# A vision tower on one core: early routing with one coded one-hot product, and attention projections as three half-precision products

## The chip, the cores and the metric

The kernel runs on one core of one Trainium2 chip. The metric is the device time of one execution in microseconds (us).

## The reference

Sixteen images of 256x256 pass a three-level Haar wavelet stage whose bands are weighted (`_L0_tok_ref`), a splat attention with 16 centers, and then, for each image with its rows as 256 tokens of 256 numbers, the last layer, cut here to its core:

```python
h = _layernorm(x, ln1_g, ln1_b)
q = (h @ Wq).reshape(Bb, Ss, H, Dh)          # k, v alike; H = 16, Dh = 16
attn = softmax(einsum("bqhd,bkhd->bhqk", q, k) / sqrt(Dh))
x = x + einsum("bhqk,bkhd->bqhd", attn, v).reshape(Bb, Ss, Dd) @ Wo
m = _layernorm(x, ln2_g, ln2_b)
xt = m.reshape(-1, Dd)                       # 4096 tokens
wts, idx = top_k(softmax(xt @ Wg), 2)        # 8 experts, two per token
wts = wts / sum(wts)
h1 = gelu(einsum("td,edf->etf", xt, W1) + b1)    # F = 1024
ye = einsum("etf,efd->etd", h1, W2) + b2
return x + sum(wts * ye[idx])
```

## The kernel before

Every engine has its program written out by hand; the order of the work is the order of these lists, and semaphores (`Count`, `Chain`) join them.

A prologue does the wavelet stage for all images. Then rounds follow, one per image, in which several images are in work at different depths (`image_round` of each engine). In round i, PE does `second_scores(i, s)` and `first_scores(i + 1, s)` for eight slots s in turn, with one other piece of work between two of them. The first scores give row maxima (DVE, L1349), the second ones the probabilities (ACT's exponential, L886). `second_scores(i, s)` waits for the probabilities of slot s - 1, `first_scores(i + 1, s)` for the maximum of slot s - 1. The pieces between that matter here, in PE's order: `values(i)` after the third second scores (L1858), `attention_input(i + 2)` (turning, L1783), `project_k(i + 2)` after the fifth first scores and `project_q(i + 2)` after the sixth second scores (both L1836). All three projections are float32 products of 128x128 weights with 128x256 inputs; each float32 product is two instructions in the trace, so a projection is eight.

The turned input `hhT` of these projections is written by ACT from `px` (`turned_input`, L853, two instructions), ahead of `front_tokens` (L814) and of the probabilities of slot 4. The high and low halves of k and q (L863, L868 on ACT, L1341, L1345 on DVE) go to SP, which copies them into the stacks that the scores read. POOL splits expert weights into halves (L650, L655), applies the second norm's gain and bias to the tokens (`expert_inputs`, L628 to L633) and loads the projection weights in the prologue; DVE copies the columns of Wq and Wk into head order there (`head_columns`, L1220). SP stores token rows and loads expert weights, the last eight parts by `load_last`; ACT and DVE split these parts (`last_high`, L1091; `last_low`, L1509).

After the last image's router logits have been read (`img_done_act`, `img_done_pe`), the routing runs once for all 32 token tiles. DVE prepares index tables (L1532 to L1540), finds the best two experts of each token (`choose`, L1544 to L1554), the weights of the two (L1558 to L1560, with ACT's exponential), and from two sums on PE (L2142, L2143) each token's rank within its expert, the tiles per expert and the position of each token and choice (L1564 to L1598). Nearly every step waits for the one before (`rstep`). Then a loop of four turns with two halves makes, for eight tile columns at a time, one-hots of the position's low part (L1608) and high part (L1609) on DVE; ACT and POOL multiply the second by the token's number (L1120, L710), and PE sums the products (L2151) into a table of slots. DVE decodes it into `src_idx` and `dst_idx` (L1614 to L1623), and the expert phase starts: POOL gathers rows, SP turns them, PE multiplies (L2167, L2177).

## Time and profile before

| | us |
|---|---|
| median of 3 runs | 1078.91 |
| lowest, highest | 1073.04, 1079.08 |
| the profiled execution | 1079.45 |
| its span in the trace | 1077.6 |

The span is the time from the first to the last instruction of the profiled execution. Times in rows are microseconds from the span's start. "[0.56 <-PE px L1783]" behind a row is the engine's idle time before it and what ended it. "x8" counts merged instructions; their time is that of all. The granted clock is the share of TensorE's full speed.

### The profile page before, as it was taken

Reading aid. Unit: us, or ns where it says so; the run is one execution under the profiler, and the core shown is the slowest. Engines: PE = TensorE matmul, PEld = TensorE weight load, DVE = VectorE, ACT = ScalarE, POOL = GpSimd, SP = SyncE. Lnnn points to the kernel's source line nnn. Section 1 sums busy time; section 2 is a strip of 40 time slices with the busy share of each in tenths; the row PEclk is TensorE's granted clock in tenths of the full one; section 3 lists DMA queues with packets and bytes.
Section 4 is the critical chain, followed back from the end, with each engine's and each line's share of the span. In section 5 each row is a group of like instructions: output and inputs, shape, how many; then the busy total and the mean of one; then the engine's idle time right before and its main releaser. Section 6 shows DMA issues by size and latency. Waiting matters only on the chain.

```text
span 1077.6 us, 24425 instructions
## 1 busy us (share of the span) xinstructions
PE 953.4 (88%) x7603; PEld 691.5 (64%) x7604; DVE 700.3 (65%) x1816; ACT 498.9 (46%) x1017; POOL 521.3 (48%) x612
## 2 busy tenths in 40 slices
PE   6989999999999999998773239999999999999994
PEld 5767555555555555555442228888888888888883
DVE  6987667777788878888736825464546464645462
ACT  3668655666666666766651113232322222222220
POOL 6011002456555555555564334555555555565643
PEclk9989988888899989999875559999999999999997
DMA  8001112333333323333344023343434423444430
GB/s 252 4 2 50 41 41 73 97 100 89 91 98 94 97 78 93 101 101 111 95 129 61 0 49 64 71 71 72 70 65 71 73 58 64 73 73 72 72 54 5
DMA packets 118305, 80.22 MB, mean 74 GB/s; under 512 B 64576, under 2 KB 110944, under 8 KB 118112
## 3 DMA queue, kind: packets, MB, share of 16 engines
q1 hardware_dynamic: 96656, 53.88, 18.2%
q0 software_dynamic: 20240, 24.77, 14.3%
q10 hardware_dynamic: 1344, 0.74, 0.3%
q8 instruction: 36, 0.59, 0.2%
q14 instruction: 29, 0.24, 0.1%
HBM read 35.00 MB, written 22.84 MB: 54 GB/s over the span
## 4 chain that ended last, share of the span: by engine, by line
PE 73%; DVE 15%; issue 5%; ACT 2%; DMA 2%; POOL 1%; SPq 1%; POOLq 0%; DVEq 0%; ACTq 0%
PE acc L2177 20%; PE big L2167 18%; PE big L1865 6%; PE acc L1924 5%; DVE work L1349 4%; PE py L1858 4%; PE py L1836 3%; PE py L1936 2%; PE acc L1836 2%; PE px L1806 2%; DVE work L1233 2%; PE px L1814 1%; PE px L1798 1%; PE big L1752 1%; PE big L1759 1%
## 5 line engine op out<-in xcount | busy, mean ns | idle before, releaser
L1130 ACT ACTIVATE work<-big,work 128x256 f32<-128x256 f32 x312 | 122.1, 476 | 286.1 <-DVE work L1637 264.9
L2167 PE MATMUL big<-work,expert_w 128*128 128x256 f16 x1872 | 212.6, 274 | 12.6 <-DMA work<-work 12.1
L2177 PE MATMUL acc<-expert_w,work 128*128 x1872 | 213.6, 274 | 10.1 <-DVE work L1637 8.6
L1349 DVE TENSOR_REDUCE work<-big 128x4 f32<-128x1024 f32 x128 | 155.7, 1216 | 82.5 <-PE big L1865 82.4
L2177 PEld LDWEIGHTS acc<-expert_w,work 128*128 128x128 f16 x1872 | 180.8, 98 | 42.4 <-issue 20.0
L2167 PEld LDWEIGHTS big<-work,expert_w 128*128 x1872 | 183.9, 98 | 35.2 <-issue 13.2
L728 POOL DMA_INDIRECT out<-work,sidx x78 | 142.8, 1831 | 48.5 <-POOL sidx L725 33.6
L1657 DVE SCALAR_TENSOR_TENSOR work<-acc,work 128x256 f32<-128x256 f32 x78 | 34.2, 480 | 182.8 <-PE acc L2177 182.8
L1865 PE MATMUL big<-work 64*128 64x256 f16 x1024 | 105.6, 293 | 17.6 <-DVE work L1349 12.7
L719 POOL DMA_INDIRECT work<-m_rows,gidx x78 | 78.7, 1008 | 44.9 <-POOL gidx L716 33.0
L1637 DVE TENSOR_TENSOR work<-work 128x1024 bf16<-128x1024 f32 x78 | 95.6, 1225 | 2.7
L1865 PEld LDWEIGHTS big<-work 64*128 64x128 f16 x1024 | 31.1, 96 | 95.2 <-issue 64.8
L886 ACT ACTIVATE expert_w<-big 128x1024 f32<-128x1024 f32 x64 | 65.2, 1018 | 14.7 <-PE big L1865 14.1
L615 POOL TENSOR_TENSOR work<-work,halfneg 128x4 f32<-128x4 f32 x16 | 16.2, 1015 | 114.5 <-DVE work L1337 114.5
L886 ACT ACTIVATE work<-big 128x1024 f32<-128x1024 f32 x64 | 65.1, 1017 | 9.1 <-PE big L1865 7.9
L655 POOL TENSOR_TENSOR expert_w<-work,expert_w 128x512 bf16<-128x512 f32 x56 | 64.8, 1157 | 4.5
L1635 DVE CAST work<-work 128x1024 f16<-128x1024 f32 x78 | 53.9, 690 | 14.2 <-ACT work L1130 7.3
L725 POOL COPY sidx<-dst_idx 128x2 uint32 (+1 forms) x39 | 14.4, 370 | 96.9 <-DVE work L1657 96.9
L605 POOL TENSOR_TENSOR work<-work,halfneg 128x2 f32<-128x2 f32 x16 | 17.5, 1094 | 80.1 <-DVE work L1302 75.5
L650 POOL CAST expert_w<-work 128x512 f16<-128x512 f32 x56 | 34.2, 610 | 41.6 <-ACT work L891 27.4
L814 ACT ACTIVATE expert_w<-expert_w,work 128x256 f32<-128x256 f32 x96 | 52.0, 591 | 1.8 <-POOL work L617 1.6
L1924 PE MATMUL acc<-expert_w,work 128*32 128x256 f32 x512 | 46.9, 498 | 0.9 <-ACT work L876 0.9
(317 smaller groups left out, 1550.6 us busy)
## 6 DMA issues: line engine op xcount, KB each, us to landing
work<-in_L_ffn_W SPq DMA_DIRECT2D x64, 256.0 KB, 2.9
work<-expert_w SPq DMA_DIRECT2D x96, 128.0 KB, 2.1
out<-expert_w SPq DMA_DIRECT2D x16, 256.0 KB, 2.2
out<-expert_w POOLq DMA_DIRECT2D x16, 256.0 KB, 4.8
m_rows<-work SPq DMA_DIRECT2D x16, 256.0 KB, 2.8
expert_w<-in_x SPq DMA_DIRECT2D x3, 1024.0 KB, 17.2
work<-m_rows,gidx POOLq DMA_INDIRECT x78, 2.8
work<-work SPq DMA_TRANSPOSE x78
```

Source lines behind the costliest of these rows:

```text
L655: g.tensor_tensor(lo[:, part_], raw, hi[:, part_], ALU.subtract).then_inc(w_lo.sem, 1)
L719: g.indirect_dma_start(xg[u][:, t, :].bitcast(U16), None, m_dram, bass.IndirectOffsetOnAxis(ap=gidx[u][:, t:t + 1], axis=0)).then_inc(x_in ...
L728: g.indirect_dma_start(sums, bass.IndirectOffsetOnAxis(ap=sidx[:, t:t + 1], axis=0), ys[:, t, :], None, bounds_check=T - 1, oob_is_err=Fal ...
L886: s.activation(probs[u % 4].rearrange("p r c q -> p (r c q)"), big[:, 1, :], ACT.Exp, scale=float(DH) ** -0.5).then_inc(exp_done.sem, 1)
L1130: last = s.activation(hf[:, f, :], big[:, half, k * TT:(k + 1) * TT], ACT.Gelu_apprx_tanh, bias=b1e[:, bass.ds(e * FC + f, 1)], scale=1.0 ...
L1349: v.tensor_reduce(mx[:, :, :, u].rearrange("p c r -> p r c"), big[:, 0, :].rearrange("p (r c k) -> p r c k", r=2, c=NS), AX.X, ALU.max, ne ...
L1635: v.tensor_copy(h_hi[:, sl], hf[:, sl]).then_inc(hi_chain.sem, 1)
L1637: v.tensor_tensor(h_lo[:, sl], hf[:, sl], h_hi[:, sl], ALU.subtract).then_inc(split_done.sem, 1)
L1865: last = t_.matmul(dst[:, r * 512 + c * 256:r * 512 + (c + 1) * 256], x[rows, s, c * P:(c + 1) * P], y[rows, s, :], start=True, stop=True)
L1924: last = t_.matmul(acc[32 * j:32 * j + 32, n, :], vext[:, c, h, :], probs[(2 * n + j // 2) % 4][:, j % 2, c, :], start=(c == 0), stop=(c = ...
L2167: last = t_.matmul(dst, w[:, bass.ds(e * (NC * F) + (c * F + f * P), P)], x[:, c, :], start=(n == 0 and c == 0), stop=(n == 2 and c == NC ...
L2177: last = t_.matmul(acc[:, 2 * t, :], x[:, f, t * P:(t + 1) * P], w[:, bass.ds(e * (FC * D) + f * D, D)], start=(f == 0 and n == 0), stop=( ...
```

## The change

Two changes are made together.

**Projections.** The weights Wq, Wk, Wv are split in the prologue by POOL into a half-precision high part and a bfloat16 low part (18 steps, `w_split`), which replaces DVE's `head_columns`. ACT writes the turned input twice: rounded to half precision (`hhT_hi`), and in float32 (`hhT`). POOL subtracts the two (`input_low`, within `expert_inputs`) into `hhT_lo`. PE forms each projection from three half-precision products; those of k are in two places, the low one (`project_k_low`) after the next second scores.

**Routing.** The best two experts of the first 26 tiles (13 images) are found within round 15 (`early_masks`), PE sums them in round 16 (`route_sums(0, NA)`), and DVE makes their positions and 52 of 64 coded rows around the last image's context and residual. After the last logits, the same steps are done for 6 tiles, and the offsets are added. A coded row is the one-hot of the position's low part times a half-precision number whose bits hold 2048 plus the token and choice (`code`). So one product per tile column, 64 in all, written out without a loop, gives the table; ACT and POOL have no part in it, and DVE decodes the bits. Four of the six `last_low` move behind `src_idx`, two behind the gates; PE waits for them before the experts.

```diff
-            for c in range(NC):
-                last = s.activation(hhT[i % 3][:, c, :], px[:, c * 256:(c + 1) * 256], ACT.Identity,
+                last = s.activation(hhT_hi[i % 3][:, c, :], px[:, c * 256:(c + 1) * 256], ACT.Identity,
+                                    bias=b1[:, c:c + 1], scale=g1[:, c:c + 1])
+            hhT_ready.sig(last)
...
+            hhT_lo_ready.prior(act, i, 1)
+            for c in range(NC):
+                last = s.activation(hhT[:, c, :], px[:, c * 256:(c + 1) * 256], ACT.Identity,
...
+        def input_low(i):
+            hhT_ready.wait(pool, i, 2)
+            g.tensor_tensor(hhT_lo[i % 3], hhT, hhT_hi[i % 3], ALU.subtract).then_inc(hhT_lo_ready.sem, 1)
...
-            project(i, flat3(acc[:, 2:4, :]), wk_, k_psum)
+            project(i, flat3(acc[:, 2:4, :]), ((wk_hi, hhT_hi), (wk_lo, hhT_hi)), True)
+
+        def project_k_low(i):
+            hhT_lo_ready.wait(pe, i, 1)
+            project(i, flat3(acc[:, 2:4, :]), ((wk_hi, hhT_lo),), False, k_psum)
...
-            project(i, py, wq, q_psum)
+            project(i, py, ((wq_hi, hhT_hi), (wq_lo, hhT_hi), (wq_hi, hhT_lo)), True, q_psum)
...
+                for n, (x, w) in enumerate(((hhT_hi, wv_hi), (hhT_hi, wv_lo), (hhT_lo, wv_hi))):
...
             if is_image(c1):
                 context(c1, 1)
+            if i == B - 1:
+                early_masks()
...
+        def code_rows(lo, hi):
+            for n in range(lo, hi):
+                v.tensor_scalar(coded[:, n, :], iota_h, posb[:, n:n + 1], code[:, n:n + 1], ALU.is_equal, ALU.mult).then_inc(coded_ready, 1)
+
+        for i in range(B):
+            image_round(i)
...
+        early_sums = column_sums(0, NA, 1)
+        ranks(0, NA, early_sums)
+        rstep(v.tensor_copy(early, early_sums[:, NA - 1, :]))
+        context(B - 1, 1)
+        positions(0, NA)
+        code_rows(0, 12)
+        residual(B - 1)
+        residual_stats(B - 1)
+        code_rows(12, 2 * NA)
...
+        choose_two(NA, NTL)
...
+        def columns_hot(g):
+            v.tensor_tensor(col_hot[g], iota_h[:, 0:NCOL].unsqueeze(1).broadcast_to([P, HB, NCOL]),
+                            posa[:, g * HB:(g + 1) * HB].unsqueeze(2).broadcast_to([P, HB, NCOL]), ALU.is_equal).then_inc(hot_ready, 1)
...
+        for n in range(2 * NTL):
+            if n % HB == 0:
+                pe.wait_ge(hot_ready, n // HB + 1)
...
+            last = t_.matmul(py[:, 0:NCOL], coded[:, n, :], col_hot[n // HB][:, n % HB, :], start=(n == 0), stop=(n == 2 * NTL - 1))
```

How ACT's list stands in a round, before, from the residual's input (L814) to k's high half (L863):

```order
L814 ACTIVATE expert_w<-expert_w,work 128x256 x2
L853 ACTIVATE work<-px,b1ln,g 128x256 [waits v_psum,hnT_psum]
L853 ACTIVATE work<-px,b1ln,g 128x256
L814 ACTIVATE expert_w<-expert_w,work 128x256 [waits sums_psum,rstd_f]
L814 ACTIVATE expert_w<-expert_w,work 128x256
L886 ACTIVATE work<-big 128x1024 [waits pv_done,p_written]
L863 CAST expert_w<-acc 128x512 [waits k_in,k_psum]
```

The same piece of ACT's list now (L854, L893, L933, L910 are the old L814, L853, L886, L863):

```order
L854 ACTIVATE expert_w<-expert_w,work 128x256 x2
L893 ACTIVATE work<-px,b1ln,g 128x256 [waits v_psum,hnT_psum]
L893 ACTIVATE work<-px,b1ln,g 128x256
L900 ACTIVATE hhT<-px,b1ln,g 128x256 [waits hhT_lo_ready]
L900 ACTIVATE hhT<-px,b1ln,g 128x256
L854 ACTIVATE expert_w<-expert_w,work 128x256 [waits sums_psum,rstd_f]
L854 ACTIVATE expert_w<-expert_w,work 128x256
L933 ACTIVATE work<-big 128x1024 [waits pv_done,p_written]
L910 CAST expert_w<-acc 128x512 [waits k_in,k_psum]
```

Two writes to `hhT` stand ahead of the front tokens and of the probabilities of slot 4.

PE's list in the same round, before, from the fifth first scores (L1865) to those after q:

```order
L1865 MATMUL big<-work 128x256 [waits max_done]
L1865 MATMUL big<-work 128x256 x3
L1836 MATMUL acc<-work,mats 128x256 [waits ctx_ready,hhT_ready]
L1836 MATMUL acc<-work,mats 128x256 x3
L1904 MATMUL px<-ident,work 16x128 [waits hhT_ready,negm_ready]
L1904 MATMUL px<-ident,work 16x128
L1865 MATMUL big<-work 128x256 [waits exp_done]
L1865 MATMUL big<-work 128x256 x3
L1836 MATMUL py<-work,mats 128x256 [waits x4_ready]
L1836 MATMUL py<-work,mats 128x256 x3
```

The same piece of PE's list now (L1945, L1906, L1984 are the old L1865, L1836, L1904):

```order
L1945 MATMUL big<-work 128x256 [waits max_done]
L1945 MATMUL big<-work 128x256 x3
L1906 MATMUL acc<-work,mats 128x256 [waits ctx_ready,hhT_ready]
L1906 MATMUL acc<-work,mats 128x256 x7
L1984 MATMUL px<-ident,work 16x128 [waits hhT_ready,negm_ready]
L1984 MATMUL px<-ident,work 16x128
L1945 MATMUL big<-work 128x256 [waits exp_done]
L1945 MATMUL big<-work 128x256 x3
L1906 MATMUL acc<-work,mats 128x256 [waits hhT_lo_ready]
L1906 MATMUL acc<-work,mats 128x256 x3
L1906 MATMUL py<-work,mats 128x256 [waits x4_ready]
L1906 MATMUL py<-work,mats 128x256 x11
```

Eight of k's products stay in place, four follow the second scores, and q has twelve.

DVE's list at the end of the images, before, from the last context's end (L1381) to the routing's first step (L1532):

```order
L1381 STREAM_TRANSPOSE work<-work 128x256 [waits half_ready,ctx_chain1]
L1388 TENSOR_TENSOR expert_w<-expert_w,py 128x512 [waits x3_ready,o_psum]
L1289 BN_STATS work<-expert_w 128x6 [waits x4_ready]
L1289 BN_STATS work<-expert_w 128x6
L1292 BN_AGGR work<-work 128x2 [waits c_chain]
L1292 BN_AGGR work<-work 128x2
L1395 TENSOR_SCALAR work<-work 128x2 [waits rstd_c,c_chain]
L1396 TENSOR_SCALAR work<-work 128x2
L1509 SCALAR_TENSOR_TENSOR expert_w<-work,expert_w 128x512 [waits m0_ready,x4_stored,last_hi] x2
L1509 SCALAR_TENSOR_TENSOR expert_w<-work,expert_w 128x512 [waits last_hi] x4
L1532 CAST work<-work 128x128 [waits img_done_pe,r_pool,img_done_act,m0_ready]
```

The same place of DVE's list now, from the last of the early positions (L1606) to the first late choosing step (L1558):

```order
L1606 CAST mats<-mats 128x52
L1610 TENSOR_SCALAR work<-mats 128x128 [waits r_dve]
L1610 TENSOR_SCALAR work<-mats 128x128 x11
L1420 TENSOR_TENSOR expert_w<-expert_w,py 128x512 [waits x3_ready,o_psum]
L1321 BN_STATS work<-expert_w 128x6 [waits x4_ready]
L1321 BN_STATS work<-expert_w 128x6
L1324 BN_AGGR work<-work 128x2 [waits c_chain]
L1324 BN_AGGR work<-work 128x2
L1427 TENSOR_SCALAR work<-work 128x2 [waits rstd_c,c_chain]
L1428 TENSOR_SCALAR work<-work 128x2
L1610 TENSOR_SCALAR work<-mats 128x128 x40
L1558 TENSOR_REDUCE mats<-lall 128x6 [waits img_done_pe,img_done_act,m0_ready]
```

Coded rows stand on both sides of the last residual (L1420), and the low halves (L1509 before) are gone from here.

## Rows read from the trace of the kernel before

**Rows 1.** Busy time by engine in three stages; columns PE, PEld, DVE, ACT, POOL, clock, DMA, GB/s

```profile
135.00:540.00 405.00, 378.04 (x2954) 217.36 (x2952) 318.28 (x713) 265.70 (x460) 208.80 (x268) 0.89 0.32 91
579.00:628.50 49.50, 12.08 (x70) 8.73 (x70) 39.84 (x84) 6.75 (x9) 14.08 (x10) 0.50 0.19 23
628.50:1077.60 449.10, 419.59 (x3744) 364.73 (x3744) 222.81 (x390) 123.43 (x313) 243.58 (x234) 0.97 0.37 65
```

**Rows 2.** Costliest groups of instructions: the expert products and the value projection

```profile
L2167 PE MATMUL big<-work,expert_w 128*128 128x256 f16 x1872 | 212.6, 274 | 12.6 <-DMA work<-work 12.1
L1858 PE MATMUL py<-mats,work 128*128 128x256 f32 x128 | 43.6, 499 | 0.0
```

**Rows 3.** Timeline of PE, one round, and the value projection two rounds earlier (first row)

```profile
386.51 3.49 PE L1858 MATMUL py<-mats,work 128*128 128x256 f32 x8
...
442.57 1.99 PE L1858 MATMUL py<-mats,work 128*128 128x256 f32 x8
...
447.11 0.39 PE L1865 MATMUL big<-work 64*128 64x256 f16 x4
...
450.64 1.99 PE L1836 MATMUL acc<-work,mats 128*128 128x256 f32 x8
...
452.77 0.39 PE L1865 MATMUL big<-work 64*128 64x256 f16 x4
```

**Rows 4.** PE alone by stretch: busy time, granted clock, DMA share, GB/s

```profile
379.00:390.00 11.00, 10.53 (x58) 0.53 0.19 42
```

**Rows 5.** Timeline of ACT in the same round: turned input, front tokens, fifth probabilities

```profile
449.04 1.02 ACT L853 ACTIVATE work<-px,b1ln,g 128x256 f32<-128x256 f32 x2 [0.56 <-PE px L1783]
449.95 1.08 ACT L814 ACTIVATE expert_w<-expert_w,work 128x256 f32<-128x256 f32 x2
450.93 1.01 ACT L886 ACTIVATE work<-big 128x1024 f32<-128x1024 f32 x1
```

**Rows 6.** Timeline of DVE and POOL in the same round

```profile
441.13 1.23 DVE L1349 TENSOR_REDUCE work<-big 128x4 f32<-128x1024 f32 x1 [1.05 <-PE big L1865]
...
445.55 1.19 DVE L1349 TENSOR_REDUCE work<-big 128x4 f32<-128x1024 f32 x1
...
449.30 1.26 POOL L628 TENSOR_TENSOR work<-work,g2b 128x512 f32<-128x512 f32 x1
...
449.40 1.19 DVE L1359 TENSOR_TENSOR work<-work 128x16 f16<-128x16 f32 x1
...
450.64 1.26 POOL L629 TENSOR_TENSOR work<-work,b2b 128x512 f32<-128x512 f32 x1
```

**Rows 7.** Timeline of DVE from the last image's residual to the end of the routing

```profile
548.27 0.69 DVE L1388 TENSOR_TENSOR expert_w<-expert_w,py 128x512 f32<-128x512 f32 x1 [5.78 <-PE py L1936]
...
566.86 0.69 DVE L1388 TENSOR_TENSOR expert_w<-expert_w,py 128x512 f32<-128x512 f32 x1 [3.87 <-PE py L1936]
...
568.80 3.69 DVE L1509 SCALAR_TENSOR_TENSOR expert_w<-work,expert_w 128x512 bf16<-128x512 f32 x6
579.03 0.26 DVE L1532 CAST work<-work 128x128 f32<-128x128 int32 x1 [6.53 <-ACTq L1113]
...
581.04 0.42 DVE L1544 TENSOR_REDUCE work<-lall 128x32 f32<-128x256 f32 x1
...
586.07 0.19 DVE L1553 TENSOR_TENSOR work<-work 128x32 f32<-128x32 f32 x1
...
587.09 0.18 DVE L1558 TENSOR_SCALAR work<-wts 128x32 f32<-128x32 f32 x1 [0.37 <-ACT wts L1115]
...
601.05 0.80 DVE L1609 TENSOR_TENSOR work<-work 128x624 f16<-128x624 f16 x1
...
626.34 0.24 DVE L1614 SCALAR_TENSOR_TENSOR work<-px,work 128x78 f32<-128x78 f32 x1 [3.02 <-PE px L2153]
...
628.25 0.20 DVE L1623 CAST src_idx<-work 128x78 uint32<-128x78 f32 x1
```

**Rows 8.** Timeline of DVE in the prologue: the eight copies of `head_columns`

```profile
50.37 1.73 DVE L1220 COPY mats<-work 128x128 f32<-128x128 f32 x8
```

More of the change, by code:

```diff
@@ new lines, in build @@
+    rt = taker(mats, 0, 1024)
+    masks = rt(2 * NTL * E)
+    mask1, mask2 = masks[:, 0:NTL * E], masks[:, NTL * E:]
+    spread_base = rt(2 * NTL * E)
+    cand, lrest = spread_base[:, 0:NTL * E], spread_base[:, NTL * E:]
+    tcmp = spread_base[:, 0:NT * E]
+    tok, emp, dest = (mask1[:, n * NCOL:(n + 1) * NCOL] for n in range(3))
+    slot16 = mask2[:, 0:NCOL // 2]
+    rt = taker(mats, 1024, 1536)
+    pos, offs = rt(2 * NTL), rt(2 * NTL)
+    lower = rt(E * E).rearrange("p (e j) -> p e j", e=E)
@@ L284, in build @@
+    col_hot = [rt(HB * NCOL // 2)]
+    cmp = rt(E * 16)
+    rt = taker(work, stacks_at + 64, stacks_at + 1024)
+    col_hot += [rt(HB * NCOL // 2) for _ in range(3)]
+    rt = taker(work, stacks_at + 3072, stacks_at + 4096)
+    col_hot += [rt(HB * NCOL // 2) for _ in range(3)]
+    rt = taker(mats, 1536, 2048)
+    col_hot += [rt(HB * NCOL // 2)]
+    col_hot = [hot_of(t) for t in col_hot]
+    coded = work[:, vext_at:vext_at + NTL * P].bitcast(F16).rearrange("p (n b) -> p n b", b=P)
     tex = sb("tex", [1, NT], I32)
@@ L704, in _ @@
         pool.wait_ge(img_done_act, 1)
[L705 removed]
+        for c in (src_ready, dst_ready):
             c.open(pool)
[L707 to L711 removed]
         def gather(j, u):
@@ L1115, in _ @@
         s.activation(wts[:, :, 1], mx2, ACT.Exp).then_inc(r_act, 1)
-        hot_rows.open(act)
-        with act.Fori(0, 2 * NTL // (2 * HB)) as r:
-            for u in range(2):
-                hot_ready.wait(act, r, u + 1)
-                s.activation(hota[:, u, :, 0, :], hot1[:, u], ACT.Copy, scale=iota_p).then_inc(hot_rows.sem, 1)
         act.wait_ge(route_done, 1)
@@ new lines, in column_sums, with ranks @@
+        def column_sums(lo, hi, done):
+            n = hi - lo
+            dve.wait_ge(r_pe, done)
+            x, y = tiles(cand, lo, hi), tiles(lrest, lo, hi)
+            rstep(v.tensor_copy(x, tiles(px[:, NTL * E:], lo, hi)))
+            s_ = 1
+            while s_ < n:
+                v.tensor_tensor(y[:, s_:], x[:, s_:], x[:, :n - s_], ALU.add)
+                rstep(v.tensor_copy(y[:, :s_], x[:, :s_]))
+                x, y, s_ = y, x, 2 * s_
+            return x
+        def ranks(lo, hi, x):
+            rank_ = tiles(rank, lo, hi)
+            rstep(v.tensor_tensor(rank_, x, tiles(px[:, NTL * E:], lo, hi), ALU.subtract))
+            rstep(v.tensor_tensor(rank_, rank_, tiles(px[:, 0:NTL * E], lo, hi), ALU.add))
@@ L1831, in attention_input, with project @@
             hnT_psum.sig(turned(px, hn))
-        def project(i, dst, w, done):
+        def project(i, dst, parts, first, done=None):
             for o in range(NC):
-                for c in range(NC):
-                    last = t_.matmul(dst[:, o * 256:(o + 1) * 256], w[:, c, o * P:(o + 1) * P], hhT[i % 3][:, c, :], start=(c == 0), stop=(c == NC - 1))
-            done.sig(last)
+                for n, (w, x) in enumerate(parts):
+                    for c in range(NC):
+                        last = t_.matmul(dst[:, o * 256:(o + 1) * 256], w[:, c, o * P:(o + 1) * P], x[i % 3][:, c, :],
+                                         start=(first and o == 0 and n == 0 and c == 0),
+                                         stop=(done is not None and o == NC - 1 and n == len(parts) - 1 and c == NC - 1))
+            if done:
+                done.sig(last)
         def project_k(i):
```

294 lines of the change are left out of this document (153 added, 141 removed).

## The prediction

> **What bounds the kernel now.** I read the stages first, then the costliest groups, then the timelines of one round and of the routing. The windows by stage show three regimes [rows 1]. From 135 to 540 us PE is busy 378.0 of 405 us at a mean granted clock of 0.89: the image rounds are PE's, closely followed by DVE with 318.3. From 579.0 to 628.5 us PE works 12.1 of 49.5 us at 0.50 and DVE 39.8: this is the routing, a serial chain of small DVE steps. From 628.5 us on the expert products run at 0.97; the change touches none of them. So the routing is worth nearly what is taken off its chain, and the projections are worth only what PE's order, and the engines that answer PE in each slot, let through.
>
> The sum is made against the profiled execution: 1079.45 us with a span of 1077.6, which is 0.5 us above the median of the three runs, so the two serve alike.
>
> **Projections on PE.** Each of three projections per image is now 12 half-precision pieces (4 for each of high by high, low by high, high by low) in place of 8 float32 pieces. The expert phase has the same piece, 128x256 with new weights each time: 212.6 us over 1872, or 0.114 us [rows 2]; twelve are 1.36 us. The eight float32 pieces take 1.99 us at the full clock and 3.49 us when it is low [rows 3]; that low one lies in a stretch with a granted clock of 0.53 [rows 4], near the 1.2 GHz level, where twelve would take some 2.7. Saved per projection on PE: about 0.6 us, or 0.8 at the low clock. For 48 projections PE alone could give back 29 us or more.
>
> What of it comes through, slot by slot:
> The values (L1858) lie between the second and the fourth `first_scores`. DVE's chain there begins with a maximum at 441.13 and ends with the third at 445.55 + 1.19 = 446.74 [rows 6], and the next `first_scores` of PE, which waits for it, starts at 447.11 [rows 3]. So at the full clock only 0.37 of the 0.6 us counts. At the low clock PE is far behind DVE and all of 0.76 counts. The 16 value projections are 43.6 us busy [rows 2]; with 1.99 and 3.49 us each that makes 8 of either kind. Gain: 8 x 0.37 + 8 x 0.76 = 9.0 us.
>
> The K slot turns from PE's into ACT's. Before, K runs from 450.64 to 452.63, then small turns, and `second_scores` follows at 452.77 [rows 3]; the probabilities it waits for ended at 450.93 + 1.01 = 451.94, so ACT was 0.8 us early [rows 5]. Now `turned_input` writes each half twice: two more L853-like instructions, whose two take 0.91 us before the next starts [rows 5]. All of it stands ahead of the front tokens and the fifth probabilities in ACT's order, so these end at 452.85, and the scores come at about 452.95, 0.18 us later than before, while PE, done with its shorter K, waits over a microsecond. For 14 rounds: +2.5 us.
>
> The Q slot has the four low K pieces and twelve of Q, 16 x 0.114 = 1.82 instead of 1.99 us: 14 x 0.17 = 2.4 us gained. The low part of the input comes from POOL, which inserts one subtraction after the step that ends at 450.64 + 1.26 = 451.90 [rows 6]. That subtraction is as wide as these (128x512), so it ends near 453.2, and PE asks for it after the scores at 453.3: hidden, by 0.1 us. If POOL is late, the high half of K on ACT and the probabilities behind it, DVE's low half and SP's stacking copies wait with PE.
>
> Projections together: -9.0 + 2.5 - 2.4 = -8.9 us. From both sides: -29 if nothing but PE decided, and +13 if ACT's 0.91 us came on top in 14 rounds and nothing were gained.
>
> **Prologue.** DVE loses the eight copies of `head_columns`, 1.73 us [rows 8], on a stretch where its dot products decide: -1.7 us. Their work, split into 18 POOL steps, stands between the weights' loading and POOL's first scales; should DVE lose it again to POOL, 0. The two prologue projections gain on PE what ACT's extra turns cost: 0.
>
> **Early masks and sums.** 26 of the 32 token tiles are now chosen in DVE's wait in round 15, between the context of image 14 and its residual, which stood idle 5.78 us until 548.27 [rows 7]. A step of the routing with a semaphore behind it costs, between 581.04 and 586.07, 0.457 us for 256 columns, and 0.19 + 0.04 us for 32 [rows 7]: 0.20 us + 1.01 ns per column. Twelve steps of about 208 columns are 4.9 us and five preparing ones 1: it just fits, if POOL leaves DVE alone. In these microseconds POOL splits weights. What that does shows in the round: a 128x16 DVE step that began at 449.40 while POOL worked from 449.30 to 450.56 took 1.19 us and ended with it [rows 6]. Seven mask steps read two tensors from SBUF, as that one does. I take half a POOL step for each and some for the copies, 5 us, and let half of it disappear in what ACT waits for there anyway (the last weights' loads): +2.5 us, bounds 0 and 11 x 1.2 = 13.
> By the Trainium skill (SBUF — State Buffer, section "Who interferes with whom") a DVE instruction with two SBUF inputs contends with a reading GpSimd instruction, and the loser blocks for the whole of it. The 1.19 us agree; taken without any interleaving luck it gives the 13 us, not my 2.5.
>
> The positions (4 x 0.41 + 0.9 us) and 12 coded rows now stand between the last context and residual(15), which waited 3.87 us until 566.86 [rows 7]: 4.3 us, so +0.4. A coded row (128x128, half precision, two scalars) is not in the trace; the nearest are the eight 128x128 float32 copies of 1.73 us, 0.22 us each [rows 8]. Between nothing and 0.22 I take 0.15, nearer the row, since half the bytes move. Forty more lie between L1396 and the logits, where the six L1509 (3.69 us) were: 6 us, ahead of 579.03; +0.5 for POOL beside them.
> The Trainium skill (VectorE: DVE Perf Modes, section on the TRN2 errata) has 58 + FD/Accel cycles at 0.96 GHz; my estimate from that at 4x is 0.09 us a row, 0.7 us off the sum for the 12 late ones. No row here shows it.
>
> **Late routing.** Before: 579.03 to 628.45, 49.4 us [rows 7]. Now, with the formula for the step: 12 choosing steps of up to 48 columns, 3.0; difference, ACT's exponential (586.07 to 587.09 before) and three gate steps, 1.85; two of the L1509, 1.23, under which PE's two small sums lie; column sums 1.6; count to first slots 1.4; ranks and positions 2.35; the 512-column spread 1.75; eight column one-hots at the 0.80 us of L1609 without POOL's multiplication beside it, 6.4; 12 coded rows 1.8; tile table 1.7, under which PE's last products lie; and 2.2 for the decoding (626.34 to 628.45 before). Sum 25.3: -24.1 us. The four loop turns of DVE, ACT, POOL and PE handing on to each other are gone; PE now follows the one-hots as they come. The four low halves put after `src_idx` (2.5 us) are covered by the gathers. Bounds of the gain: 12 us if each step costs half as much again (37.9), 28 if coded rows are cheap and the one-hots hide more.
>
> **Sum.** 1079.45 - 8.9 - 1.7 + 2.5 + 0.4 + 0.5 - 24.1 = 1048.2; I say 1048.
>
> **Rivals.**
> PE alone decides the rounds: the idle in the K slot is filled by PE being ahead elsewhere, and the whole 29 us come. For it: PE's 378 of 405 us. Against: ACT's and DVE's chains in the slots. 1048 - 20 = 1028. Chance 0.12.
> ACT takes the rounds: +13 instead of -8.9, so 1070. For it: the K slot as worked out. Against: ACT is busy only 266 of 405 us. Chance 0.13.
> The lock of DVE and POOL: mask steps cost 13 us, and the sums and coded rows beside POOL another 8, all ahead of the last image's logits: 1048 - 3 + 21 = 1066. Chance 0.12.
> The clock, on the slower side: PE's new idle stretch of over a microsecond before `second_scores` (fifth) makes the granted clock fall there in each round, a second time. PE has such idle stretches at the round's end already, and after them the clock lay at 0.53 for most of 11 us [rows 4]. One more such stretch costs some 5 us of PE's time per round, 14 x 5 = 70: 1118. It turns the sign from 2.2 us per round on. Against it: the new gap is followed by dense products, not by the eight-column logits. Chance 0.05.
> My forecast has 0.55; 0.03 lies elsewhere.
>
> **How the numbers follow.** A measurement of this kernel tells about 1% (11 us) from no change. Forecast, first rival, most of the lock's case and under half of ACT's are faster than 1068: 0.87. The rest of these two and a weak clock case are within 1%: 0.08. The clock's case: 0.05. The range reaches from near the first rival to the lock's case, 1030 to 1066.
>
> **What would show it.** Right: the stretch from the last logits to `src_idx` near 25 us; rounds about 0.5 us shorter; PE idle before the fifth `second_scores`, ended by ACT. Wrong: residual(14) or (15) more than 5 us after their product; PE waiting for POOL's subtraction; a second stretch at the low clock in a round; coded rows of over 0.25 us.

## The result, and the profile after

| us | before | after |
|---|---|---|
| median | 1078.83 (7 runs, 1073.04 to 1080.05) | 1063.61 (7 runs, 1061.75 to 1069.49) |
| ratio after / before | | 0.986, 95% interval 0.984 to 0.988 |
| profiled execution, its span | 1079.45, 1077.6 | 1063.25, 1061.2 |

The change gains 15.2 us, just under half of the 31 us forecast. The two profiled executions differ by 16.4 us in their spans, so they can be used to find the rest. I follow three marks that both traces have: mark 1, 5 and 16 are the starts of PE's first splat product (L1798 before, L1867 after) of the first, fifth and sixteenth image; behind them come residual(15), the first late choosing step (before: the routing's first step) and `src_idx`.

| stretch | before | after | difference | forecast |
|---|---|---|---|---|
| start to mark 5 | 141.73 | 146.23 | +4.5 | -1.7 |
| mark 5 to mark 16, eleven rounds | 315.53 | 308.03 | -7.5 | -8.9 (all rounds) |
| mark 16 to residual(15) | 109.60 | 116.06 | +6.5 | +2.9 |
| residual(15) to the first step behind the last logits | 12.17 | 16.65 | +4.5 | +0.5 |
| from there to `src_idx` | 49.22 | 24.20 | -25.0 | -24.1 |
| `src_idx` to the end | 449.35 | 450.03 | +0.7 | 0 |

The marks that the table rests on, first before, then after:

```profile
141.73 1.07 PE L1798 MATMUL px<-cT,expert_w 128*128 128x16 f32 x8
457.26 1.07 PE L1798 MATMUL px<-cT,expert_w 128*128 128x16 f32 x8
```

```profile
146.23 1.06 PE L1867 MATMUL px<-cT,expert_w 128*128 128x16 f32 x8
454.26 1.07 PE L1867 MATMUL px<-cT,expert_w 128*128 128x16 f32 x8
```

The late routing came as forecast, and the rounds nearly so. Three stretches that were to cost 1.7 us together took 15.5: the first, the third and the fourth. Of the 6.5 us of the third, 3.5 lie ahead of residual(14) and 3.0 between residual(14) and residual(15).

Windows by stage of the changed kernel (columns as in [rows 1]):

```profile
135.00:540.00 405.00, 361.86 (x3173) 201.54 (x3172) 326.52 (x724) 281.89 (x497) 223.89 (x283) 0.90 0.33 91
540.00:587.00 47.00, 22.40 (x144) 14.31 (x141) 45.55 (x116) 15.20 (x26) 28.26 (x30) 0.65 0.44 107
587.00:611.40 24.40, 6.63 (x68) 5.11 (x68) 22.38 (x83) 0.23 (x1) 0.00 (x0) 0.50 0.21 3
```

In the rounds PE has 16 us less to do than in [rows 1]. The second line is the new trouble: from 540 us to the first late choosing step DVE is busy 45.55 of 47 us and POOL 28.26. The third is the late routing, DVE's alone.

DVE's timeline from the early masks to `src_idx` answers to [rows 7]:

```profile
540.49 0.37 DVE L1558 TENSOR_REDUCE mats<-lall 128x26 f32<-128x208 f32 x1
540.89 0.81 DVE L1559 TENSOR_TENSOR mats<-lall,mats 128x208 f32<-128x208 f32 x1
...
543.68 1.33 DVE L1566 SCALAR_TENSOR_TENSOR mats<-mats,lall 128x208 f32<-128x208 f32 x1
...
548.76 0.69 DVE L1420 TENSOR_TENSOR expert_w<-expert_w,py 128x512 f32<-128x512 f32 x1
...
555.70 2.65 DVE L1587 TENSOR_TENSOR mats<-mats 128x192 f32<-128x192 f32 x1
558.28 1.23 DVE L1588 COPY mats<-mats 128x16 f32<-128x16 f32 x1
...
563.26 0.72 DVE L1402 STREAM_TRANSPOSE work<-acc 128x512 f32<-128x512 f32 x1
...
567.64 2.77 DVE L1610 TENSOR_SCALAR work<-mats 128x128 f16<-128x128 f16 x12
570.32 0.68 DVE L1420 TENSOR_TENSOR expert_w<-expert_w,py 128x512 f32<-128x512 f32 x1
...
572.25 14.80 DVE L1610 TENSOR_SCALAR work<-mats 128x128 f16<-128x128 f16 x40
586.97 0.19 DVE L1558 TENSOR_REDUCE mats<-lall 128x6 f32<-128x48 f32 x1
...
611.17 0.20 DVE L1690 CAST src_idx<-mats 128x78 uint32<-128x78 f32 x1
```

and POOL's beside it:

```profile
556.38 1.75 POOL L670 TENSOR_TENSOR work<-work,g2b 128x512 f32<-128x512 f32 x1
...
574.85 1.33 POOL L670 TENSOR_TENSOR work<-work,g2b 128x512 f32<-128x512 f32 x1 [1.20 <-ACT work L854]
...
581.99 1.22 POOL L738 TENSOR_TENSOR expert_w<-work,expert_w 128x512 bf16<-128x512 f32 x1
```

What PE had ready meanwhile, the product of residual(14) and that of the last context:

```profile
543.68 1.13 PE L2016 MATMUL py<-mats,work 128*128 128x256 f32 x4
...
556.97 1.94 PE L2004 MATMUL acc<-expert_w,work 128*32 128x256 f32 x16
```

The reduction of 208 columns takes 0.37 us, as the formula has it. The steps of the same width that read two tensors take 0.66 to 1.33 us while POOL works, and 0.38 when it has stopped (the last one, at 548.35). The twelve mask steps last 8.2 us, and residual(14) comes 4.0 us after its product, which PE ended at 544.8. A sum step of 192 columns (L1587), which takes 0.36 us alone (in `e4_sums_late` below), lasts 2.65 us while POOL's gain runs, and the copy of 16 columns behind it (L1588) 1.23. The last context (L1402 at 563.26) comes 4.3 us after its product, which PE ended at 558.9. A coded row takes 2.77 / 12 = 0.23 us where POOL is idle, and 14.80 / 40 = 0.37 us where POOL works from 572.6 to 583.2.

PE in a round, in answer to [rows 3] (the first two rows are the values at the low and at the full clock, the last is from a later round):

```profile
296.70 2.74 PE L1937 MATMUL py<-mats,work 128*128 128x256 f16 x12
...
354.19 1.48 PE L1937 MATMUL py<-mats,work 128*128 128x256 f16 x12
...
361.95 1.05 PE L1906 MATMUL acc<-work,mats 128*128 128x256 f16 x8
...
364.22 0.39 PE L1945 MATMUL big<-work 64*128 64x256 f16 x4 [1.01 <-ACT work L933]
...
476.87 0.61 PE L1906 MATMUL acc<-work,mats 128*128 128x256 bf16 x4 [1.04 <-POOL work L642]
```

The values take 1.48 and 2.74 us in place of 1.99 and 3.49. In the K slot PE waits 1.01 us for ACT's fifth probabilities, as worked out, and does so in eleven rounds in a row. In 8 of the rounds it also waits for POOL's low part, 6.2 us in all.

In the prologue the new POOL steps came to lie beside DVE's dot products. POOL, DVE and PE there:

```profile
24.56 3.56 POOL L631 CAST mats<-work 128x128 f16<-128x128 f32 x8 [6.53 <-DMA mats<-in_L_ffn_Wo]
28.07 0.67 POOL L632 CAST mats<-hhT 128x512 f16<-128x512 f32 x1
28.83 4.02 POOL L637 TENSOR_TENSOR mats<-work,mats 128x128 bf16<-128x128 f32 x8
```

```profile
25.34 0.60 DVE L1265 CUSTOM_DVE_ANT_1 work<-expert_w 128x256 f32<-128x256 f32 x1 [4.33 <-ACT expert_w L825]
...
33.07 1.37 DVE L1265 CUSTOM_DVE_ANT_1 work<-expert_w 128x256 f32<-128x256 f32 x1
...
36.84 0.41 DVE L1265 CUSTOM_DVE_ANT_1 work<-expert_w 128x256 f32<-128x256 f32 x1
```

```profile
42.12 0.58 PE L1804 MATMUL acc<-expert_w 128*128 128x4 f32 x2 [2.83 <-DVE expert_w L1267]
```

DVE's dot products of 256 columns take 0.41 us alone, and 0.55 to 1.37 beside POOL's splitting. PE then stands idle for 2.83 us, and its next products run at the low clock (granted 0.66 from 40 to 50 us). In the kernel before it waits 0.22 us there, and the granted clock of these 10 us is 1.00.

### The profile page after: what moved, and what is told of

Same layout as the page of the kernel before. It is cut to its first block, busy times and chain, and to the rows that moved or that the text cites. A ratio compares the mean times of both kernels' runs of the same rounds, so it can differ in the third digit from the quotient of the medians.

```text
span 1061.2 us, 24826 instructions
## 1 busy us (share of the span) xinstructions
PE 926.2 (87%) x7797; PEld 668.5 (63%) x7798; DVE 726.0 (68%) x1896; ACT 505.3 (48%) x1041; POOL 533.4 (50%) x637
## 3 DMA queue, kind: packets, MB, share of 16 engines
q0 software_dynamic: 20240, 24.77, 14.8%
## 4 chain that ended last, share of the span: by engine, by line
PE 65%; DVE 21%; issue 6%; ACT 4%; POOL 1%; DMA 1%; ACTq 1%; POOLq 0%; SPq 0%; DVEq 0%
PE acc L2269 20%; PE big L2259 19%; PE big L1945 5%; PE acc L2004 5%; DVE work L1381 5%; PE py L1937 2%; PE py L1906 2%; DVE work L1610 2%; PE px L1875 2%; DVE work L1265 2%; PE big L1821 1%; PE big L1828 1%; PE px L1883 1%; PE px L1867 1%; DVE work L1402 1%
## 5 line engine op out<-in xcount | busy, mean ns | idle before, releaser
L1381 DVE TENSOR_REDUCE work<-big 128x4 f32<-128x1024 f32 x128 | 155.8, 1217 | 66.1 <-PE big L1945 66.0
L768 POOL DMA_INDIRECT out<-work,sidx x78 | 140.4, 1799 | 50.3 <-POOL sidx L765 34.2
L1945 PE MATMUL big<-work 64*128 64x256 f16 x1024 | 104.6, 291 | 31.7 <-ACT work L933 13.2
L1945 PEld LDWEIGHTS big<-work 64*128 64x128 f16 x1024 | 31.0, 96 | 107.8 <-issue 59.0
L933 ACT ACTIVATE expert_w<-big 128x1024 f32<-128x1024 f32 x64 | 65.3, 1020 | 12.8 <-PE big L1945 12.0
L933 ACT ACTIVATE work<-big 128x1024 f32<-128x1024 f32 x64 | 65.3, 1020 | 9.0 <-PE big L1945 8.2
L854 ACT ACTIVATE expert_w<-expert_w,work 128x256 f32<-128x256 f32 x96 | 52.1, 595 | 3.7 <-POOL work L659 3.7
L756 POOL COPY gidx<-src_idx 128x2 uint32 (+1 forms) x39 | 27.6, 709 | 40.2 <-DVEq L63 28.2
## 6 DMA issues: line engine op xcount, KB each, us to landing
expert_w<-in_x SPq DMA_DIRECT2D x3, 1024.0 KB, 16.4
```

Source lines behind the costliest of these rows:

```text
L768: g.indirect_dma_start(sums, bass.IndirectOffsetOnAxis(ap=sidx[:, t:t + 1], axis=0), ys[:, t, :], None, bounds_check=T - 1, oob_is_err=Fal ...
L933: s.activation(probs[u % 4].rearrange("p r c q -> p (r c q)"), big[:, 1, :], ACT.Exp, scale=float(DH) ** -0.5).then_inc(exp_done.sem, 1)
L1381: v.tensor_reduce(mx[:, :, :, u].rearrange("p c r -> p r c"), big[:, 0, :].rearrange("p (r c k) -> p r c k", r=2, c=NS), AX.X, ALU.max, ne ...
L1945: last = t_.matmul(dst[:, r * 512 + c * 256:r * 512 + (c + 1) * 256], x[rows, s, c * P:(c + 1) * P], y[rows, s, :], start=True, stop=True)
```

## The experiments

Two theories went in. The first: the two big terms came as forecast, and DVE and POOL, blocking each other, took the rest in three places. The second: a part of the gain never was there (ACT's second write, the chain of logits, the clock). Traces of all kernels were read by the same marks.

### Which part gives what

`e1_projections` is the kernel before with the projections' part of the diff alone; `e2_routing` is it with the routing's part alone.

> The projections' part alone, on the routing of before. Theory A (a comparison of the two traces: the prologue loses 4.5 us by 146 us, the rounds win 7.5 us between 146 and 457 us): net -3 us, 1076, and the routing stretch as before. Theory B (the forecast: -8.9 in the rounds, -1.7 in the prologue): 1068.

> The routing's part alone, with float32 projections. Theory A (the gain of 24 us in the late steps is given back in part ahead of the last logits, where DVE is full): -13 us, 1066, with src_idx some 14 us earlier than before and the first late choosing step about 11 us later. Theory B (the forecast: -24.1 + 2.5 + 0.4 + 0.5): -20.7 us, 1058. The two parts add up in either theory: this ratio times that of the projections alone gives 0.986 within 0.3%.

Measured: projections alone 1077.55 us, ratio 0.9985 (0.9945 to 1.0025); routing alone 1067.48, ratio 0.988 (0.9845 to 0.991). The product, 0.9865, is the changed kernel's 0.986: the parts add up within their intervals, and the first theory's split is right in both. Eleven rounds take 315.5 us with the old projections (before and `e2_routing` within 0.04 us of each other), and 304.6 to 311.5 in the thirteen traces with the new ones in this order; the mean, 28.09 us a round in place of 28.68, is 0.59 us less. So the rounds do give what the slots allow, and with the projections alone the prologue takes about half of it back: mark 5 is at 146.28, 4.5 us late, and mark 16 at 452.85, 4.4 us early. The trace is 3.5 us shorter in all, and the interval of the ratio takes in no change.

The two runs also part the 6.5 us between mark 16 and residual(15). With the routing alone residual(14) comes 3.5 us later after mark 16 than before, and residual(15) 3.0 us later after residual(14); with the projections alone it is 0.2 and 0.8 us. Both delays are the routing's.

The prologue is not the same in each execution. `e2_routing`, which has the old projections, has mark 5 at 143.44, 1.7 us later than before. In the eight traces with the splitting where the change puts it, mark 5 lies between 144.09 and 148.19, later than in either.

### The end of the images

`e5_rows_behind` moves the 40 rows behind the late one-hots, where POOL is idle:

```diff
-        code_rows(12, 2 * NA)
...
-        code_rows(2 * NA, 2 * NTL)
+        code_rows(12, 2 * NTL)
```

> The 40 early coded rows that lie ahead of the last logits stand behind the late column one-hots instead, where POOL is idle. Theory A (a row costs 0.23 us alone, and 0.4 to 0.7 us in the stretches where POOL works): the late choosing starts as soon as the last logits are read, 5.4 us earlier; all 52 rows there take 0.23 us each, 12.0 us, so src_idx comes 3 to 4 us later than now: 1066 to 1068. Theory B (the 40 rows are slow by their own length or place, not by POOL): 0.37 us each there too, src_idx 9 us later: 1073.

```profile
581.29 0.20 DVE L1558 TENSOR_REDUCE mats<-lall 128x6 f32<-128x48 f32 x1 [8.96 <-ACTq L1160]
...
597.97 11.68 DVE L1610 TENSOR_SCALAR work<-mats 128x128 f16<-128x128 f16 x52
...
615.24 0.19 DVE L1689 CAST src_idx<-mats 128x78 uint32<-128x78 f32 x1
```

These DVE rows are what theory A had: 0.225 us for each of the 52 rows, the choosing 5.7 us earlier and now waiting for the logits' reader, `src_idx` 4.1 us later; 1066.92 us in its only execution. So 14.80 - 40 x 0.225 = 5.8 us of the 40 rows are POOL's doing, and the other 9 would have fitted into DVE's wait of 8.96.

`e4_sums_late` puts the early sums behind the last context, and all rows behind the last residual:

```diff
+        context(B - 1, 1)
         early_sums = column_sums(0, NA, 1)
         ranks(0, NA, early_sums)
         rstep(v.tensor_copy(early, early_sums[:, NA - 1, :]))
-        context(B - 1, 1)
-        positions(0, NA)
-        code_rows(0, 12)
         residual(B - 1)
         residual_stats(B - 1)
-        code_rows(12, 2 * NA)
+        positions(0, NA)
+        code_rows(0, 2 * NA)
```

> The early column sums and ranks stand behind the last context, and positions and all 52 rows behind the last residual's statistics. Theory A (DVE is full from 537 to 611 us, so only the sum of its work counts, and an earlier residual only turns into an earlier end of POOL and ACT): residual(15) comes about 5 us earlier, the column sums lose less to POOL (4 to 6 us in place of 9.4), the late choosing starts 2 to 5 us earlier; total -2 to -4 us. Theory B (the chain from the last residual to the last logits sets the start of the late choosing): -5 us or more. Theory C (nothing is gained, the rows lose to POOL what the sums save): 0.

```profile
561.50 0.72 DVE L1402 STREAM_TRANSPOSE work<-acc 128x512 f32<-128x512 f32 x1 [5.07 <-PE acc L2003]
...
568.43 0.69 DVE L1420 TENSOR_TENSOR expert_w<-expert_w,py 128x512 f32<-128x512 f32 x1 [0.37 <-PE py L2015]
...
572.85 17.18 DVE L1610 TENSOR_SCALAR work<-mats 128x128 f16<-128x128 f16 x52
```

Theory C: the sums and ranks take 3.6 us there in place of 9.4, and residual(15) comes 17.1 us after residual(14) in place of 21.6; but DVE now idles 5.07 us ahead of the context, and the 52 rows last 17.18 us beside POOL. From residual(14) to `src_idx` it is 62.8 us, against 62.4. The ratio, 0.987 (0.9835 to 0.9905), is that of the changed kernel. An earlier residual is worth nothing while DVE's list is full.

`e8_act_rows` gives 28 rows to ACT, which idles 12.46 us here:

```diff
+                    s.activation(far[:, n - n0, :], iota_h, ACT.Abs, bias=nposb[:, n:n + 1])
...
+                    s.activation(coded[:, n, :], far[:, n - n0, :], ACT.Relu, bias=code[:, n:n + 1], scale=ncode[:, n:n + 1])
...
+        far_rows(DVE_ROWS + ACT_ROWS, 2 * NA)
         act.wait_ge(r_dve, ROUTE_MASKS)
         s.activation(wts[:, :, 1], mx2, ACT.Exp).then_inc(r_act, 1)
```

> 28 of the 52 early coded rows are made by ACT, two instructions each (absolute value of the difference, then a rectified product that leaves the code where it is zero), 10 ahead of the last expert tokens and 18 behind the last logits; DVE makes 24, all behind the last residual. Theory A (DVE is full from 537 to 611 us): the last residual comes 2.5 us earlier, the late choosing starts 7 to 8 us earlier, right behind the last logits, and src_idx 6 to 8 us earlier: 1056 to 1058. Theory B (the late steps then wait for ACT's rows or for PE): src_idx within 3 us: 1061 to 1064.

ACT's rows, and what DVE then waits for:

```profile
591.38 1.86 ACT L1157 ACTIVATE hhT<-mats,hhT 128x128 f16<-128x128 f16 x6
593.27 2.42 ACT L1161 ACTIVATE work<-hhT,mats 128x128 f16<-128x128 f16 x6
...
604.28 0.21 ACT L1184 ACTIVATE wts<-mats 128x32 f32<-128x32 f32 x1
```

```profile
604.59 0.18 DVE L1660 TENSOR_SCALAR mats<-wts 128x32 f32<-128x32 f32 x1 [9.29 <-ACT wts L1184]
```

A miss, 1076.25 us, ratio 0.995 (0.992 to 0.997): a row on ACT takes (1.86 + 2.42) / 6 = 0.71 us, and the exponential of the gates stood behind 18 of them. From residual(14) to `src_idx` it is 68.1 us, 5.7 more than in the changed kernel; the other 7 us of its loss were not followed. By the Trainium skill (ScalarE: Activation LUTs, section "What ACT_TABLE_LOAD costs") an instruction costs 186 ns and 0.833 ns a column, and each pointer operand 93 ns more. My estimate from that, for 128 columns, is 0.386 us with one such operand and 0.479 with two; the trace agrees, with medians of 0.386 and 0.478 us for one instruction. The page would have told the placing wrong beforehand.

`e9_late` draws the sum of these: three doubling steps of the sums ahead of the last context and two behind it, positions ahead of residual(15), 22 rows between residual and logits, 24 on ACT behind the exponential, six more late on DVE.

```diff
+        early_sums = column_sums(0, NA, 1, lambda: context(B - 1, 1))
...
+        code_rows(0, EARLY_ROWS)
...
         code_rows(2 * NA, 2 * NTL)
+        code_rows(EARLY_ROWS, 2 * NA - ACT_ROWS)
```

> The end of the images rearranged so that DVE has less to do ahead of the last logits: three of the five doubling steps of the early sums ahead of the last context and two behind it, positions ahead of the last residual, only 22 coded rows between residual and logits, 24 rows on ACT behind the exponential of the late choosing (0.71 us each, as measured), six more rows on DVE late. Theory A (with DVE relieved, the chain residual, POOL, logits of 11.1 us sets the late start): the last residual 3.5 to 4.5 us earlier, the late choosing starts within 1 us of the last logits and 8 to 10 us earlier, src_idx 6 to 9 us earlier: 1055 to 1058. Theory B (PE then waits for ACT's rows): src_idx under 4 us earlier: 1060 to 1063.

```profile
573.48 10.81 DVE L1628 TENSOR_SCALAR work<-mats 128x128 f16<-128x128 f16 x22
```

From residual(14) to `src_idx` 56.4 us in place of 62.4 (and 80.0 before): 6.0 us, in theory A's range at its low end. The last logits are read 2.0 us before the choosing starts: 22 rows last 10.81 us, 0.49 each, as nearly all of them lie beside POOL. The median is 1061.82, ratio 0.980 (0.9765 to 0.984): the total lies in theory B's range. 1.9 us are given back behind `src_idx`, 452.0 us to the end in place of 450.0. Every kernel with rows on ACT gives back 1.2 to 2.0 us there; I did not follow that up.

### The K slot

`e6_act_order` moves the float32 write and the front tokens behind the fifth probabilities, and q's high products ahead of k's low ones:

```diff
                 turned_input(n2)
+            if is_image(i):
+                probabilities(i, 4)
+            if is_image(n2):
+                turned_full(n2)
             if is_image(n4):
                 front_tokens(n4)
-            if is_image(i):
-                probabilities(i, 4)
...
-                project_k_low(n2)
                 project_q(n2)
+                project_k_low(n2)
+                project_q_low(n2)
```

> In a round ACT writes the float32 copy of the turned input and the front tokens behind the probabilities of slot 4, and PE does the eight high products of q ahead of the low ones of k. Theory A (PE's wait of 1.0 us before the fifth-slot second scores is ACT's list; POOL's subtraction then comes 1 us later, but is asked for 1 us later too): the wait goes, rounds at the high clock take 26.4 to 26.6 in place of 27.05 us, total -6 to -9 us, 1055 to 1058. Theory B (the time of the wait is taken up elsewhere, by DVE's low half of k or the maxima): the wait moves, the rounds stay within 0.2 us: 1063. Theory C (POOL's low part is now waited for): PE idles over 0.5 us before the low product of k.

PE in this slot:

```profile
341.20 0.39 PE L1954 MATMUL big<-work 64*128 64x256 f16 x4
...
343.07 1.39 PE L1912 MATMUL py<-work,mats 128*128 128x256 f16 x8 [1.48 <-DVE expert_w L1426]
```

Theory B. PE's second scores no longer wait; q's first product now waits 1.48 us for DVE's residual, which frees `py`, and in the next round 0.67; over the whole trace k's and q's products wait 21.1 us for it, against 2.9 in the changed kernel. The rounds are no shorter (28.57 us), and the kernel is no faster than the changed one, probably slower: 1071.22, ratio 0.991 (0.988 to 0.994). The second under PE's wait is DVE's, not ACT's to give.

### The prologue

`e3_split_late` puts the splitting behind POOL's first front scales; `e7_split_early` lets POOL wait for the three weight loads alone, with the casts ahead of the Wo loads and the subtractions behind them.

```diff
             if is_image(i + 5):
                 front_scales(i + 5)
+            if i == FIRST_ROUND:
+                split_weights()
```

```diff
-        pool.wait_ge(const_ld, 16 * 20)
+            pool.wait_ge(w_in, 16 * 3)
```

> POOL's 18 splitting steps of the weights stand behind its first front scales (62 us) in place of 24.6 us. Theory A (beside these steps DVE's dot products of 24 to 34 us grow, PE stands idle behind them and then works at the low clock): the DVE products of 25 to 35 us are back at 0.42 and 0.28 us, the PE wait of 2.83 us ahead of 42.1 us is gone, the event at 67.4 us comes 4 to 5.6 us earlier; some 2 us are lost again beside the later dot products: -2 to -4 us, 1060 to 1062. Theory B (the prologue is slower for another reason, such as ACT's or PE's order): no change, 1063.6.

> POOL's splitting waits for the three weight loads alone; its nine casts run at about 13 to 17 us, its nine subtractions at about 22 to 28 us, so that most of it lies ahead of DVE's dot products. Theory A (the prologue loses what DVE's products lose to POOL, and what PE's clock makes of that): the event at 67.4 us comes at 62 to 64 us and the one at 146.2 at 140 to 143 us; total -4 to -6 us, 1058 to 1060. Theory B (from 63 us on the prologue is slower for another reason, ACT's second write and PE's shorter products): 67.4 goes to 63 to 65 us, but 146.2 stays within 1.5 us: 1062 to 1063.

Late: the dot products of 27 us are back at 0.43 and 0.29 us and mark 1 at 63.74, but those of 61 to 67 us take 0.56 to 0.89 now, PE idles 5.98 us behind them, and mark 5 is at 150.94. The block moved with POOL: 1072.66, ratio 0.990 (0.983 to 0.997). Early: mark 1 at 64.78, mark 5 at 146.55 in the profiled execution, the slowest of its six; the median 1063.11, ratio 0.982 (0.979 to 0.985). By its numbers this is theory B, but the cause that theory B names was not shown by it, and the runs `e10_both` and `e12_both_again` below, with the same splitting, have mark 5 11.7 us apart.

With the rearranged end, the early splitting was run as `e10_both`, and both it and the changed kernel once more side by side:

> The same end of the images with POOL's splitting of the weights ahead of most of DVE's dot products. If the two parts are independent, the ratio to before is that of the rearranged end less what the early splitting gave by itself (0.4%, about 4 us): 1051 to 1055. If the prologue's gain is lost again in the first rounds: as the rearranged end alone, 1055 to 1058.

> The changed kernel once more, on one chip with the next one. Theory A (the spread of single executions, 1054 to 1072 us, is that of the granted clock from one execution to the next, not of the kernel): the median within 3 us of 1063.6, and over the executions the time falls as the granted clock rises, about 1 us per 0.001.

> The kernel with the rearranged end and the early splitting once more, beside the changed kernel. Theory A (its end is 5 to 8 us shorter in every execution, whatever the clock does in the rounds): faster than the changed kernel by 4 to 9 us in the medians, and by as much at equal granted clock. Theory B (what the end gains, the clock of the rounds takes back): medians within 2 us of each other.

1063.45, ratio 0.982 (0.978 to 0.986), slower than either case expected; again 1063.02, 0.984 (0.9805 to 0.987), beside 1065.29, 0.9865 (0.984 to 0.9895), of the changed kernel. The medians differ by 2.3 us, between the two theories, while the stretch from residual(14) to `src_idx` is 6.0 us shorter in both traces. Most single executions go with their mean granted clock: 1070.43 us at 0.905 and 1060.93 at 0.914 for the changed kernel, 1070.92 at 0.905 and 1059.15 at 0.915 for the other, about 1 us per 0.001; one does not (1068.58 at 0.912), and which of the two follows from the other was not tried. The two profiled executions of this one kernel have spans of 1053.7 and 1069.2 us, and most of the difference is in the prologue: mark 5 is at 142.81 and at 154.50. In the second, DVE, POOL and PE:

```profile
13.38 5.14 DVE L1256 TENSOR_SCALAR work<-work,kone 128x2048 f16<-128x2048 f16 x3
...
20.99 3.96 DVE L1268 TENSOR_TENSOR expert_w<-expert_w 64x192 f32<-64x192 f32 x1
```

```profile
21.11 3.58 POOL L645 TENSOR_TENSOR mats<-work,mats 128x128 bf16<-128x128 f32 x8
```

```profile
27.46 1.97 PE L1814 MATMUL acc<-ident,expert_w 128*128 128x128 f32 x8 [5.71 <-DVE expert_w L1272]
```

One DVE step of 0.34 us stood through eight subtractions of POOL one after the other, 3.96 us, and PE waited 5.71 us for the maps behind it. The first execution, at the same place:

```profile
13.38 2.54 DVE L1256 TENSOR_SCALAR work<-work,kone 128x2048 f16<-128x2048 f16 x3
```

```profile
13.31 4.87 POOL L612 CAST mats<-work 128x128 f16<-128x128 f32 x8
```

Here POOL's casts were the longer ones (4.87 us, against 2.79 in the second) and DVE's three f16 products took 2.54 in place of 5.14. Who loses is not the same each time.

`e13_split_gap` therefore takes POOL away from DVE: the nine casts go to ACT in its wait ahead of the maps, POOL's nine subtractions wait for DVE's last map step (with the end as in `e9_late`). `e14_projections_gap` has this splitting on the routing of before.

```diff
-        pool.wait_ge(const_ld, 16 * 20)
+        pool.wait_ge(maps_half, 2)
...
         coefs_in(1)
+        act.wait_ge(w_in, 16 * 3)
...
+                    s.copy(cols_of(hi)[:, :, o, r], heads_of(raw)[:, :, o, r]).then_inc(w_split, 1)
+        s.copy(wv_hi, hhT).then_inc(w_split, 1)
```

> The rearranged end, and the weights' splitting with next to nothing beside DVE: the nine casts on ACT in its wait ahead of the maps (16 to 20 us), POOL's nine subtractions behind DVE's last map step (21 us), in DVE's wait of 4.3 us. Theory A (POOL and DVE block each other by turns, which costs the prologue 2 to 10 us, another amount in each execution): the event at 67.4 us at 62 to 64 us, the one at 146.2 at 140 to 143 us, no DVE step of 20 to 30 us over twice its usual time, and 4 to 6 us faster than the rearranged end alone: 1056 to 1058. Theory B (the prologue is slower for ACT's second write and its waits too): 63 to 65 and 144 to 146 us: 1060 to 1062.

> The projections alone on the routing of before, with the splitting placed as in the other kernel of this pair. Theory A (the rounds give 8 to 9 us, and only the prologue took them back): 1069 to 1072, a ratio of 0.990 to 0.993. Theory B (they bring next to nothing here, whatever the prologue does): as the projections alone before, a ratio over 0.996.

DVE and POOL of the first:

```profile
18.64 0.34 DVE L1264 TENSOR_TENSOR expert_w<-expert_w 64x192 f32<-64x192 f32 x1
24.91 0.83 DVE L1280 CUSTOM_DVE_ANT_1 work<-expert_w 128x256 f32<-128x256 f32 x1 [4.31 <-ACT expert_w L823]
```

```profile
20.68 3.66 POOL L635 TENSOR_TENSOR mats<-work,mats 128x128 bf16<-128x128 f32 x8 [2.65 <-DVE expert_w L1268]
24.30 1.16 POOL L636 TENSOR_TENSOR mats<-hhT,mats 128x512 bf16<-128x512 f32 x1
```

Only one dot product is slowed now. Mark 1 is at 61.10, 2.4 us ahead of the kernel before and 6.3 ahead of the changed one; mark 5 at 143.0, as theory A has it, still 1.3 behind before. The median is 1055.89 us, ratio 0.980 (0.976 to 0.983), six runs from 1053.86 to 1062.2: the lowest median of all, and faster than the changed kernel, whose intervals lie just above (0.984 to 0.988, 0.984 to 0.9895). Of the 4 to 6 us that theory A had over `e9_late`, the traces show 3.0 at mark 5; the ratios, 0.980 for both, do not tell the two kernels apart. The projections alone with it are 1075.40, ratio 0.997 (0.994 to 0.999). That is theory B's number (over 0.996); the interval just leaves out no change, and it does not part this placing from the first one (0.9985, 0.9945 to 1.0025). Its rounds give 0.55 us each, its mark 5 is 0.7 us late, and behind mark 16 it loses 1.2 us to before up to `src_idx`. Which engine takes these last was not tried.

## Why the prediction was wrong

**What held.** The late routing, 24.4 us to the end of `src_idx` against 25.3 forecast. The projections in the rounds: 14 x 0.59 = 8.3 us against 8.9, with the wait for ACT of 1.0 us, and the values shorter by 0.51 us at the full clock and 0.75 at the low one, where it had 0.6 and 0.8. The wait is on ACT only by name: with ACT's list changed it was DVE's residual. "hidden, by 0.1 us" was too fine a margin for POOL's subtraction, which PE waited for in 8 rounds, 6.2 us in all. The three terms of the -8.9 were not measured one by one, so that their sum comes so near in spite of these waits is in part luck. The clock's rival did not come: the mean granted clock of the rounds' stretch is 0.90, and was 0.89 [rows 1].

**The steps that failed** have one main cause, POOL beside DVE, and it was known: the prediction had it as a rival with a chance of 0.12 and priced it at +21 us on the end of the images. That rival's 1066 us lie near the 1063.6 measured, but not by its parts: the end of the images lost 11.0 us (6.5 + 4.5), and the prologue, which the rival left out, 4.5.

- "should DVE lose it again to POOL, 0" was the whole weighing of 18 new POOL steps in the prologue. They came to lie on DVE's dot products, and beyond what these lost, PE's products behind its idle time ran at the low clock: +4.5 us in place of -1.7. In the second profile of the same kernel PE idled 1.51 us there, the granted clock stayed at 1.00, and it was +2.4; `e2_routing`, without these steps, was 1.7 us late itself. Where POOL was kept out of DVE's way, mark 1 came 2.4 us ahead of before, as the step had it and a little more; at mark 5 that gain was gone (1.3 us late), and where it went is not explained.
- "Early masks and sums": +2.5 had masks in it and no line for the sums and ranks, though they stand in the heading. They took 9.4 us ahead of the last context, 3.6 without POOL, and residual(15) came 3.0 us later after residual(14), where the sum has 0.4 for the positions and rows. The masks were priced nearly right: 8.2 us against 4.9 and up to 5 more, and residual(14) 3.5 us later against +2.5.
- "Forty more lie between L1396 and the logits ...: 6 us, ...; +0.5 for POOL beside them": 14.8 us, and the late choosing started 4.5 us later behind residual(15). The row's own length was 0.225 us, where I took 0.15 and had 0.22 as the upper bound; 9 us of them would still have been hidden in DVE's wait, as `e5_rows_behind` lets one reckon. POOL's 5.8 us were not.

The rule that I cited for two SBUF inputs has a second half that I left out. By the Trainium skill (SBUF — State Buffer, section "Who interferes with whom") copies, casts and `tensor_scalar` in a mode that uses both ports contend with POOL as well, `tensor_reduce` never does, and issue order decides who blocks. The traces agree with the outcomes: the copy of 16 columns at 1.23 us against 0.17, the coded rows at 0.49 against 0.225, the three f16 products at 5.14 against 2.08, the reductions at 0.37 throughout, and POOL's casts at 4.87 or 2.79 us in two executions of one kernel. Which mode a step ran in, and which of two asked first, they do not show.

## What to carry to other kernels

Before work is moved into an engine's idle time, list what the other engine of the pair DVE and POOL does in that time: copies, coded rows, two-input steps and dot products on DVE were held up there, a copy of 0.17 us for 1.23 and a two-input step of 0.34 us for 3.96; reductions were not (0.37 us throughout). A stretch in which an engine is idle on the path is worth filling only up to its length: work beyond it belongs behind the event that it waits for (here 22 rows at 0.49 us overran it by 2.0 us, so some 18 would have fitted). And steps that no profile shows yet (new instructions in a prologue) need a line in the sum of their own, with the neighbours that they will have.

## What was not expected of the hardware

One kernel's prologue up to mark 5 took 142.8 us in one execution and 154.5 in another. In the longer one DVE lost 2.6 us at its f16 products and 3.6 at one two-input step beside POOL, and the granted clock was 0.77 from 20 to 30 us and 0.66 from 70 to 80, where the shorter one had 1.00 and 0.87; that these are the whole of the difference was not shown. Its executions spread from 1054 to 1071 us. And a DVE step of 0.34 us stood still through eight POOL instructions in a row, not through one.
